# Two-block transformer kernel on eight cores: the decay masks are read back in two transfers, the second one after the experts' results are added

**Profile.** How to read it: one execution, slowest core, us unless ns; L and a number is a source line. 1 busy time by engine, 2 the same in 40 slices (tenths; PEclk the granted TensorE clock), 3 DMA queues, 4 the chain that set the end, 5 groups by cost and what they waited for, 6 DMA issues and landing times.

```text
span 76.9 us, 1858 instructions; the slowest of 8 cores (74.8 to 76.9 us)
## 1 busy us (share of the span) xinstructions
PE 63.8 (83%) x713; PEld 45.0 (58%) x713; DVE 62.8 (82%) x156; ACT 48.0 (62%) x103; POOL 21.8 (28%) x35
## 2 busy tenths in 40 slices
PE   4987877998899878999999899389699999878120
PEld 1326534886478456667796575057597897767010
DVE  0089999899999989997959978547899898966790
ACT  3276288059999855998599876702845069569300
POOL 7030000600799920009200003700000770491000
PEclk9999999999999999999999999999999999999996
DMA  0928999999997100000477967840000000000002
GB/s 5 192 81 187 239 288 292 343 335 333 309 310 272 61 13 0 0 0 0 80 73 136 173 111 173 199 155 0 9 0 0 0 0 9 0 0 0 4 0 68
DMA packets 4586, 8.55 MB, mean 111 GB/s; under 512 B 834, under 2 KB 3682, under 8 KB 4322
## 3 DMA queue, kind: packets, MB, share of 16 engines
q1 hardware_dynamic: 4000, 8.23, 40.3%
q10 hardware_dynamic: 578, 0.21, 1.8%
HBM read 8.29 MB, written 0.16 MB: 110 GB/s over the span
## 4 chain that ended last, share of the span: by engine, by line
PE 42%; DVE 36%; ACT 9%; issue 5%; DMA 4%; DVEq 1%
DVE fwd_odd L998 5%; DVE row_max L1079 5%; PE bank L597 4%; DMA lead<-in_lead 4%; PE bank L862 4%; ACT L400 3%; PE bank L762 3%; DVE fwd_even L998 3%; DVE row_max L1087 3%; DVE bwd_odd L996 3%; PE bank L891 3%; PE bank L873 3%; PE bank L664 2%; PE bank L856 2%; DVE bwd_even L996 2%
## 5 line engine op out<-in xcount | busy, mean ns | idle before, releaser
L400 ACT ACT_TABLE_LOAD x6 | 7.7, 1283 | 1.2 <-PEq L1402 1.2
L588 PE MATMUL bank<-consts_bf 128*128 128x256 bf16 (+1 forms) x24 | 5.0, 311 | 1.5 <-DVE q_heads L1095 1.0
L605 PE MATMUL bank<-still 128*128 128x512 bf16 x15 | 5.0, 492 | 1.1 <-POOL still L325 1.1
L996 DVE TENSOR_TENSOR_SCAN bwd_odd<-seq,numbers 128x255 f32<-128x255 f32 (+1 forms) x8 | 5.6, 719 | 0.0
L998 DVE TENSOR_TENSOR_SCAN fwd_even<-numbers,seq 128x256 f32<-128x256 f32 x8 | 5.3, 680 | 0.0
L1265 DVE TENSOR_TENSOR probs<-bank,wmask 128x1024 f32<-128x1024 f32 x4 | 4.8, 1218 | 0.6 <-PE bank L891 0.6
L996 DVE TENSOR_TENSOR_SCAN bwd_even<-seq,numbers 128x255 f32<-128x255 f32 x8 | 5.2, 670 | 0.0
L998 DVE TENSOR_TENSOR_SCAN fwd_odd<-numbers,seq 128x256 f32<-128x256 f32 (+1 forms) x8 | 5.1, 675 | 0.0
L456 ACT ACTIVATE probs<-bank 128x1024 f32<-128x1024 f32 x4 | 3.9, 1020 | 1.9 <-PE bank L597 1.9
L1079 DVE TENSOR_REDUCE row_max<-bank 128x4 f32<-128x1024 f32 x4 | 4.8, 1220 | 0.0
L635 PE MATMUL bank<-z,weights 128*128 128x256 f32 x16 | 3.9, 388 | 0.4 <-DVE z L1054 0.4
(11 more groups left out here) (251 smaller groups left out, 182.9 us busy)
## 6 DMA issues: line engine op xcount, KB each, us to landing
switch<-in_switch SPq DMA_DIRECT2D x1, 2048.0 KB, 15.2
wmask<-decay_rows SPq DMA_DIRECT2D x1, 2048.0 KB, 16.4
weights<-in_weights SPq DMA_DIRECT2D x1, 1280.0 KB, 18.0
weights<-in_weights SPq DMA_DIRECT2D x1, 768.0 KB, 7.0
weights<-in_weights SPq DMA_DIRECT2D x1, 512.0 KB, 10.0
consts<-in_consts SPq DMA_DIRECT2D x1, 470.5 KB, 8.4
fk<-in_fside SPq DMA_DIRECT2D x1, 256.0 KB, 3.0
x<-in_x SPq DMA_DIRECT2D x1, 256.0 KB, 3.9
```

Source lines behind the costliest of these rows:

```text
L400: A.add_instruction(mybir.InstLoadActFuncSet(name=nc.get_next_instruction_name(), act_func_set_id=which))
L588: mm(four(base + g, n)[:, :, masked_at[kind]], identb, (later if masked_at is LATER else later_turned).unsqueeze(1).to_broadcast([P, 512 / ...
L605: mm(bk(at), still[:, 0:P], still[:], start=True, stop=True)
L996: return V.tensor_tensor_scan(b, seq[:, m, k, 1:T][:, ::-1], decay.to_broadcast([P, T - 1]), 0.0, ALU.add, ALU.mult)
```

**Old kernel.**

| what | value |
|---|---|
| time, median of 3 runs | 80.31 us (80.2 to 81.47) |
| the profiled execution's own time | 79.55 us |
| its span, slowest core (6) | 76.9 us |
| busy share of the span on core 6 | PE 83%, DVE 82%, ACT 62%, POOL 28% |
| chain that ended last | PE 42%, DVE 36%, ACT 9%, issue 5%, DMA 4% |
| granted TensorE clock, by core | 0.983 to 0.996 |
| DMA queues | q1 4000 packets, 8.23 MB; q8 "instruction" 5 packets, 0.08 MB |
| pause of TensorE inside L837, by core | core 4 0.90 us, core 6 1.45 us, core 7 1.18 us; none on the others |

**Computes.**

```python
x = x + attention(bi_wkv(x, fside, ...))          # layer 0: softmax attention, 16 heads
x = x + experts(bi_wkv(x, fside, ...))            # layer 0: top-2 of 8 experts, then @ w3
# layer 1
r, k, v = xr @ Wr.T, xk @ Wk.T, xv @ Wv.T         # from x shifted by one token and mixed
pw = w ** max(i - j - 1, 0)
w_mat = where(i > j, pw, where(i == j, u, 0))     # the decay masks, one for each head
att = (r @ k) * w_mat
y = att @ v + (r @ state) * w ** i
out = groupnorm(y) * gamma * silu(xg @ Wg.T) @ Wo.T
x = x + out
x = x + fp8_matmul(bi_wkv(x, fside, ...))         # layer 1: last projection
```

**Patch.** The one read of `wmask` becomes two of 1 MB each. The first, with head pairs 0 to 7, is issued where the whole was. The second, with pairs 8 to 15, is issued when both halves of the experts' sum are done (`ffn`), and has a semaphore of its own, which the steps 2 and 3 of the products wait for.

```diff
             sp.wait_ge(s["rows_out"], 32)
             sp.wait_ge(s["av_full"], len(GROUPS))
-            sp.dma_start(wmask[:].rearrange("p g t e -> p g (t e)"),
-                         bass.AP(rows.tensor, 0, [[2, P], [4 * P, H1 // 2], [1, 2 * P]])).then_inc(s["wmask"], 16)
+            half = H1 // 4
+            sp.dma_start(wmask[:, 0:half].rearrange("p g t e -> p g (t e)"),
+                         bass.AP(rows.tensor, 0, [[2, P], [4 * P, half], [1, 2 * P]])).then_inc(s["wmask"], 16)
+            sp.wait_ge(s["ffn"], NB)
+            sp.dma_start(wmask[:, half:2 * half].rearrange("p g t e -> p g (t e)"),
+                         bass.AP(rows.tensor, half * 4 * P,
+                                 [[2, P], [4 * P, half], [1, 2 * P]])).then_inc(s["wmask_odd"], 16)
 
             sp.wait_ge(s["out_ready"], 1)
...
             def decay_scores(n):
                 dve.wait_ge(s["score_full"], n + 1)
-                dve.wait_ge(s["wmask"], 16)
+                dve.wait_ge(s[("wmask", "wmask_odd")[n // 2]], 16)
                 kb, rp = divmod(n, 2)
```

**After the run.** The kernel now needs 3.3% less time.

The changed kernel took 77.58 us (median of 4 executions, 77.2 to 78.04). The ratio to the kernel before is 0.967, with a 95% interval of 0.957 to 0.977. A second measurement, with 7 executions of before, gave 79.69 to 77.47 us, ratio 0.975 (0.968 to 0.983). So the change saves 2.2 to 2.7 us.

What follows compares the result with a forecast made beforehand. TensorE was taken to set the pace, the slowest core setting the time. Removing core 6's 1.45 us stop, floored by undisturbed cores, gave 80.31 - 1.3 = 79.0 us, range 78.3 to 80.2.

Steps and rivals of the forecast that it cites:

- The stop: TensorE halts mid-way in L837's 32 small matmuls, 1.45 us on core 6; read as an instruction fetch held behind mask packets.
- The pause, not the split: Between the mask halves, queues are empty from about 44 to 50.5 us, so the instruction block needed at 48.8 comes in time.
- empty queues: After the first mask half lands near 43.6 us, queues stay empty until 50.5, letting TensorE's instruction block through.
- a fetch asked for only at 48.8 us: In the experts' second product, even an instruction request made at 48.8 us would come in time, with the queues empty.
- The wait added for the second half: Second mask half lands near 58.7 us, its first reader stands at 62.3 without the stop, so 3.6 us to spare: hidden.
- The sum: Whole kernel: 80.31 us less core 6's 1.45 us stop, floored by undisturbed cores, gives 80.31 - 1.3 = 79.0 us.
- floor: Undisturbed cores' spans, 75.1 to 75.8 us, limit the gain to 1.1 to 1.6 us below core 6's 76.9.
- span term: Slowest core's span, 76.9 us on core 6, loses its stop down to the undisturbed cores; 1.3 us taken off the time.

**Why the forecast had the right cause and too small a gain.**

The main cause of the outcome, outright: with the read in one piece, a 16 KB packet of TensorE's instructions could come as late as 47 to 49 us, behind mask packets. TensorE then stood still for 0.6 to 2.3 us in the middle of the experts' second product, on three or four of the eight cores, and the slowest core is the time. With half the masks held back until the experts' sums were done, the packet started by 45.0 us at the latest and no core stopped: ratio 0.967 in the first measurement (80.2 and 80.31 to 77.58 us) and 0.975 in the second (79.69 to 77.47).

- **The stop was read as a late fetch of instructions: shown.** In the kernel before, the packet started at 47.4, 48.0 and 47.5 us on the three cores that stopped and at 42.5 or earlier on the five that did not. Over 15 stops in four kernels TensorE went on 1.0 to 1.6 us after the packet had ended. With the mask read untouched and TensorE's program made 22 matmuls longer at its start (24 tiny ones in, two large ones out), the packet went ahead on all 8 cores, none stopped, and the time fell to 78.32 us, ratio 0.981. The Trainium skill, "Runtime: NRT & Kernel Launch", section "Instruction fetch mechanics", says that each sequencer fetches its instructions in blocks of 16 KiB through a DMA queue of its own, and that the cost is mostly hidden. The traces agree with the blocks and the queue, but here the cost was not hidden: 1.45 us on the slowest core.
- **The pause, not the split, was said to help: shown.** With both halves issued at once four cores stopped and the kernel took 79.42 and 79.95 us, as before the change. With the masks cut to a quarter it took 77.39 us, beside 77.47 of the changed kernel, so what is left of the traffic costs nothing more. The reason was put too simply, though. The packet did not wait for empty queues: on seven cores it started at 40.8 to 45.0 us, from 3.9 us ahead of the first half's last packet to just behind it. And the forecast held that a fetch asked for only at 48.8 us, when the code was needed, would come in time too. No run had so late a fetch. But the packet itself takes 0.9 us or more, and TensorE went on 1.0 to 1.6 us after its end, so by these numbers such a fetch would have stopped TensorE for about 2 us or more (an estimate).
- **The wait added for the second half was said to be hidden: right.** It was forecast to land at 58.7 us, 3.6 us ahead of its first reader. It landed at 59.4, since a half takes 9.0 us and not 8.2, 2.7 us ahead.
- **The sum is the step that failed.** It took the time to fall by what the longest span loses, 1.3 us, and came to 79.0 us with 78.3 as the lowest. Its floor was also misread: the five cores that did not stop have spans of 74.8 to 75.8 us, not 75.1 to 75.8, and 76.9 less these is 1.1 to 2.1, not 1.1 to 1.6. The size of the span term was still about right: 76.9 to 75.7 us in the profiled executions (1.2), and 77.2 to 75.65 in the medians of the second measurement (1.55). A second term was missing, put at nothing without a reason: the time also holds what comes after the last instruction of the span. That fell too, from a median of 2.6 us to 1.8 us over the executions of the second measurement. The two together account for its 2.2 us. The kernel before shows what differs. After the end of its span, core 6 fetched one more instruction packet, here in the stretch 77 to 80 us; core 0, which did not stop, had none:

```profile
DMA packets 1, 0.02 MB, mean 5 GB/s; under 512 B 0, under 2 KB 0, under 8 KB 0
...
q8 instruction: 1, 0.02, 2.3%
```

  It started at 78.7 us, 1.8 us behind the span's end, and the execution took 79.55 us. In the profiled execution of the changed kernel only core 4 had one (at 77.0 us, span 75.0), and the time, 77.73 us, is 2.7 us above that core's span, as long an end as before the change. All 15 stopped cores of the profiles had such a packet, and only 7 of the 41 that did not stop (the kernel with the moved code, whose borders lie elsewhere, left out). That this packet is what the longer end waits for was not tried; it fits, and stays argued.
- **What is left.** In the first measurement the gain was 2.7 us, from 80.2 and 80.31 to 77.58, some 0.5 us more than in the second. The kernel before was slower there by about that much; why is open, as there are no spans of those executions. The forecast also set the stops of one profiled execution (79.55 us) against a median of 80.31, whose stops it did not know.
- **What was not settled.** What holds the packet back is more than the mask packets of its own core. With the whole read issued some 2 us later, six cores had no packet by 37.9 to 39.4 us, when their own masks began, and the kernel took 82.29 us. With a quarter of the masks, two cores saw theirs 2 to 3 us after their own last mask packet. The Trainium skill, "DMA: Bandwidth & Descriptors", section "Queues, rings and completion order", says that a DMA engine takes turns between its queues, packet by packet. By such turns it would go through behind one packet of the other queue; here it came more than 11 us after those of the cores that were ahead. So the traces do not agree with it for this packet, unless it was asked for that much later on those cores, which the traces do not show. Whether other cores' reads are in the way was not tried.

**What to carry to other kernels.**

An "issue" gap in the middle of a run of equal matmuls, on some cores and not on others, is worth a look at the instruction queue: find the packet that ends shortly before the engine goes on, 1.0 to 1.6 us here. Then keep a large read from covering the whole stretch in which that packet must come, by holding back the part that is needed last; merely cutting it in two did nothing. And judge such a gap by the slowest of all cores over several executions, since which core loses changes each time, and by the time and not the span alone.

**What was not expected of the hardware.**

- Putting 24 tiny matmuls in the place of two large ones at the start of TensorE's program made the kernel faster, ratio 0.981, without a change to any data or to the mask read. In the same kernel one core ran its matmuls at half pace until about 10 us.
- Starting the 2 MB read 2 us later made it slower, ratio 1.034: stops of up to 2.28 us, and behind a stop of 2.27 us a granted clock of 0.64 over 3 us.
- One packet of 16 KB, which took 0.9 us on most cores, started 12 us later on some cores than on others in one execution (35.6 against 48.0 us).
- On two cores 16 KB of instructions moved while the output was written, and the write landed in 2.4 to 2.6 us instead of 1.6.
- What the time holds beyond the last recorded instruction is not constant: 2.5 to 2.8 us in 13 of 15 executions of before, 1.8 to 1.9 us in six of eight of the changed kernel.
